# One query tile of the last head group beside every FFN block instead of every second, and the output projection ahead of hidden chunk 18 instead of 36

## What was changed

The list of steps beside the FFN blocks is rewritten: every block `n` below 32 gets one tile (96 + n), where before every even block below 64 got one. The up matmuls are cut in two halves of 8, with the three parts of the last tile's transposes ahead of, between and behind the halves; values follow every even block up to 32. The output projection moves from ahead of block 72 to ahead of block 36 (`OP` is in chunks of two blocks), weights are signed one a block instead of two every second block, and the loads of the last heads' keys and values move with their tiles. Beside the projections, the third part of the transposes moves from matmul 20 to 18 of a slot and the values from 26 to 23.

```diff
-OP = 36
+OP = 18
@@ beside_projections
-            for part, m in enumerate((2, 10, 20)):
+            for part, m in enumerate((2, 10, 18)):
                 at[4 + 28 * (j + 1) + m] = ("t", j, part)
     for p in range(47):
-        at[4 + 28 * (2 * p + 2) + 26] = ("av", p)
+        at[4 + 28 * (2 * p + 2) + 23] = ("av", p)
@@ beside_gate
     for n in range(2 * FC):
         if n == 2 * OP:
             steps.append(("out",))
-        j = 96 + n // 2
-        if n % 2 == 0 and n < 64:
+        j = 96 + n
+        if n < 32:
             steps += [("g", n, 0, 8), ("s", j), ("g", n, 8, 16)]
         else:
             steps.append(("g", n, 0, 16))
-        if n == 64:
+        if n == 32:
             steps.append(("last",))
-        if n <= 65:
-            steps += [("t", j - 1, 0), ("u", n), ("t", j - 1, 1)] if n % 2 == 0 else [("t", j - 1, 2), ("u", n)]
-            if n % 2 == 1 and j % 2 == 0:
-                steps.append(("av", (j - 2) // 2))
+        if n <= 32:
+            steps += [("t", j - 1, 0), ("u", n, 0, 8), ("t", j - 1, 1), ("u", n, 8, 16), ("t", j - 1, 2)]
         else:
-            steps.append(("u", n))
+            steps.append(("u", n, 0, 16))
+        if n in range(0, 33, 2):
+            steps.append(("av", 47 + n // 2))
@@ tensor: up(n) becomes up(n, k0, k1), with the waits at k0 == 0
@@ vector
-                if step[0] == "u":
+                if step[0] == "u" and step[3] == DC:
...
-                    if n == 2 * OP:
+                    if n == 64:
                         for s in range(8):
                             e.wait_ge(s_sst[s], 64)
@@ scalar
-                    if n % 2 == 0 and n < 64:
-                        exponentials(96 + n // 2)
-                    if n % 2 == 1 and nsigned != NWO:
-                        next_sign()
+                    if n < 32:
+                        exponentials(96 + n)
+                    if nsigned != NWO:
                         next_sign()
@@ gpsimd, behind load_weights(n)
-                if n == 24:
+                if n == 16:
                     load_keys(14)
-                elif n == 28:
+                elif n == 19:
                     load_values(14)
-                elif n == 40:
+                elif n == 24:
                     load_keys(15)
-                elif n == 44:
+                elif n == 27:
                     load_values(15)
```

More of the change, by code:

```diff
@@ L415, in gate, with up @@
                     mm.then_inc(s_g, 1)
-            def up(n):
+            def up(n, k0, k1):
                 hc, qb = divmod(n, 2)
                 ld = gate_load(hc) + 1
[L420 to L424, removed]
+                if k0 == 0:
+                    if qb == 0:
+                        e.wait_ge(s_sign, signs_through(ld))
+                    if n > 0:
+                        e.wait_ge(s_gate, n)
+                for k in range(k0, k1):
                     w0 = ws_col(ld % 8) + k * 128
@@ L427, in up @@
                                   start=(k == 0), stop=(k == DC - 1))
-                mm.then_inc(s_u, 1)
+                if k1 == DC:
+                    mm.then_inc(s_u, 1)
             def output_projection():
@@ L477, in _ @@
                 elif step[0] == "u":
-                    up(step[1])
+                    up(*step[1:])
                 elif step[0] == "s":
```

## The computation

```python
xn = _layernorm(x)                                   # x: (2, 4096, 2048)
# attention
q = (x @ Wq).reshape(b, s, H, Dh)                    # k and v in the same way
scores = jnp.einsum('bqhd,bkhd->bhqk', q, k)
scores = jnp.where(mask, -jnp.inf, scores)           # diff < 0 or diff >= 2048
attn = softmax(scores / sqrt(Dh))
ctx = jnp.einsum('bhqk,bkhd->bqhd', attn, v); s = ctx @ Wo
# FFN, 8192 hidden
xq = activation_quant(rms_norm(x))
g = silu(xq @ sign(W_g).T); u = xq @ sign(W_u).T
f = (g * u) @ sign(W_d).T
x = x + s * silu(f)
```

## Baseline

| what | before |
|---|---|
| time, median of 3 runs | 2706.57 us (2705.88 to 2707.34) |
| profiled execution, its own time | 2706.54 us |
| span of its slowest core, from first to last instruction | 2704.8 us (cores 2698.6 to 2704.8) |
| mean granted TensorE clock, by core | 0.994 to 0.996 |
| TensorE matmul busy | 2617.5 us (97%) |
| ScalarE, VectorE busy | 1151.1 us (43%), 941.3 us (35%) |
| chain of waits, share of TensorE | 90% |

### One profiled run, no edit

One profiled execution on the slowest core, in us unless ns is written; L12 is line 12 of the kernel. 1 busy time (PEld: TensorE's weight loads), 2 busy tenths in 40 slices (PEclk: granted clock), 3 DMA queues, 4 the chain that ended last, 5 costly groups with the idle time before them and its releaser, 6 DMA issues.

```text
span 2704.8 us, 38002 instructions; the slowest of 8 cores (2698.6 to 2704.8 us)
## 1 busy us (share of the span) xinstructions
PE 2617.5 (97%) x14720; PEld 1314.9 (49%) x14720; DVE 941.3 (35%) x1674; ACT 1151.1 (43%) x1041; POOL 147.0 (5%) x272
## 2 busy tenths in 40 slices
PE   4899999999999999999999999999999999999998
PEld 2444455555555555555555555444444444444443
DVE  3374355555555555544433433111111010101011
ACT  4576344444444444555555555202333333233331
POOL 0000000000000000000000000000000000000000
PEclk9999999999999999999999999999999999999999
DMA  7654514131331433533444333676444447486681
GB/s 191 168 156 115 161 53 104 57 100 61 75 92 36 106 77 88 137 87 69 86 77 89 68 65 65 134 144 130 78 78 78 75 74 145 89 156 131 118 167 44
DMA packets 98461, 272.00 MB, mean 101 GB/s; under 512 B 8560, under 2 KB 41328, under 8 KB 93552
## 3 DMA queue, kind: packets, MB, share of 16 engines
q0 software_dynamic: 37568, 163.60, 32.3%
q1 hardware_dynamic: 57264, 80.82, 10.0%
q10 hardware_dynamic: 3456, 25.17, 3.2%
HBM read 349.24 MB, written 54.53 MB: 149 GB/s over the span
## 4 chain that ended last, share of the span: by engine, by line
PE 90%; DVE 3%; DMA 3%; issue 2%; ACT 1%; ACTq 0%; DVEq 0%; SPq 0%
PE pa L426 16%; PE pa L412 16%; PE pa L320 12%; PE sc L503 10%; PE pa L317 9%; PE pav L347 5%; PE pav L390 4%; PE pa L503 4%; PE sc L340 4%; PE sc L444 3%; DMA AR<-x_tm 2%; PE pav L503 2%; PE sc L320 2%; PE sc L317 2%; PE pa L444 1%
## 5 line engine op out<-in xcount | busy, mean ns | idle before, releaser
L788 ACT ACTIVATE AR<-AR 128x2048 bf16<-128x2048 bf16 x192 | 359.0, 1903 | 331.9 <-DMA AR<-wd 234.7
L412 PE MATMUL pa<-AR 128*128 128x512 bf16 x2048 | 468.1, 379 | 2.1 <-DVE AR L594 1.1
L426 PE MATMUL pa<-AR 128*128 128x512 bf16 x2048 | 462.9, 379 | 1.9 <-DVE AR L658 1.9
L782 ACT COPY AR<-pav 128x1024 bf16<-128x1024 bf16 x190 | 192.3, 1012 | 463.1 <-PE pav L347 463.1
L320 PE MATMUL pa<-AR 128*128 128x512 bf16 x1536 | 366.3, 379 | 0.9 <-ACT AR L720 0.9
L613 DVE CUSTOM_DVE_ANT_0 sc<-sc,MASK 128x1920 f32<-128x1920 f32 x128 | 277.2, 2165 | 105.3 <-PE sc L340 105.2
L426 PEld LDWEIGHTS pa<-AR 128*128 128x128 bf16 x2048 | 197.5, 98 | 232.1 <-issue 2.4
L412 PEld LDWEIGHTS pa<-AR 128*128 128x128 bf16 x2048 | 196.8, 98 | 228.6 <-issue 3.0
L503 PE MATMUL sc<-AR 128*128 128x512 bf16 x1280 | 286.7, 379 | 0.0
L658 DVE TENSOR_TENSOR AR<-pa,SIL 128x512 bf16<-128x512 f32 x128 | 88.6, 692 | 565.6 <-PE pa L426 553.9
L317 PE MATMUL pa<-AR 128*128 128x512 bf16 x1152 | 274.5, 379 | 0.0
(11 more groups left out here) (83 smaller groups left out, 1951.9 us busy)
## 6 DMA issues: line engine op xcount, KB each, us to landing
AR<-wg POOLq DMA_DIRECT2D x64, 512.0 KB, 6.5
AR<-wu POOLq DMA_DIRECT2D x64, 512.0 KB, 8.6
AR<-wd POOLq DMA_DIRECT2D x64, 512.0 KB, 6.1
AR<-x_tm ACTq DMA_DIRECT2D x16, 1024.0 KB, 6.5
d_v<-AR SPq DMA_DIRECT2D x24, 512.0 KB, 2.9
d_k<-AR SPq DMA_DIRECT2D x24, 512.0 KB, 6.6
AR<-d_k POOLq DMA_DIRECT2D x16, 768.0 KB, 6.8
AR<-d_v POOLq DMA_DIRECT2D x16, 768.0 KB, 7.6
```

The lines of the kernel that those rows point to most:

```text
L412: mm = e.matmul(BANK[6], AR[:, w0:w0 + 128], tokens(0, qb, k), start=(k == 0), stop=(k == DC - 1))
L426: mm = e.matmul(BANK[7], AR[:, w0:w0 + 128], tokens(0, qb, k), start=(k == 0), stop=(k == DC - 1))
L782: e.copy(AR[:, c0 + r0 * 128:c0 + r1 * 128], PT[:, 0:(r1 - r0) * 128]).then_inc(s_pt, 1)
L788: e.sign(AR[:, w0:w0 + 2048], AR[:, w0:w0 + 2048]).then_inc(s_sign, 1)
```

## On the chip

The kernel now needs 0.94% more time.

The changed kernel takes 2732.66 us, the kernel before 2706.95 us beside it. These are medians of four executions each, 25.7 us apart; one of each four ran 9% and 14% longer (in the changed kernel's, one die had a lower granted clock), and without it the medians are 2731.70 and 2706.57 us, 25.1 us apart, which is how all ratios here are formed. The ratio is 1.0094, with a 95% interval of 1.0079 to 1.011: the changed kernel is 0.9% slower.

The account below looks back on a forecast made before the run. TensorE was taken to set the time where the change acts; 2706.6 - 3 + 21.5 + 10.5 + 2 gave 2737 to 2738 us. It predicted 2737 us, 8 times in 10 between 2722 and 2746, with a 0.91 chance of slower.

Parts of the forecast that it names:

- Where TensorE is never idle, a denser weave can only add gaps: FFN stage: no matmul group waited in 400 us; the change removes no TensorE work, so only fills or makes gaps.
- The gap ahead of the values: Even FFN blocks: values wait for the last transpose's eviction behind the gate product, 1.3 us at 17 blocks, +21.5 us.
- The short waits of the second transposes: Second transposes wait for a copy that the longer maximum delays, about 0.07 us in 32 blocks: +2 us.
- The projection stage: Projection slots: 15.3 us of normalization waits stay but for 1 us; 0.1 us saved in each of 24 other slots: -3 us.
- The wait for the context: Ahead of the output projection: context there at about 1743, where TensorE would want it at 1732: +10.5 us.

## Looking back

### Why the prediction was right

The main cause of the measured loss of 25.7 us is that the values now stand right behind the last transpose that they read, at the end of every second FFN block. TensorE stood still there for 1.17 us in 13 blocks and 1.28 us in four, about 20 us in all. Of 1.17 us, 0.63 is the round trip to VectorE and back, and 0.54 is a queue: the 0.21 us copy of the transpose stood behind the 0.69 us gate product. With VectorE's order of these two swapped and nothing else, the gap fell to 0.63 us and the stage by 9.2 us. With the values moved behind the first half of the next gate matmuls the stage fell by 15.1 us. With that and the output projection two chunks later, the kernel took 2710.1 us against 2706.9 before the change, so these two account for nearly all of the loss.

- **Where TensorE is never idle, a denser weave can only add gaps.** The prediction began with that, from a stage in which no group of matmuls waited. It held: the 36 FFN blocks that no longer stand ahead of the output projection saved nothing, as they come behind it.
- **The gap ahead of the values, forecast at 1.3 us and 21.5 us in all.** It measured 1.17 us, or 1.28 in one of four, about 20 us in all. The durations read from the kernel before were right: 0.27 us from the last matmul to the product, 0.61 in it, 0.21 in the copy, 0.14 instead of the assumed 0.25 us back to TensorE. The Trainium skill, in PSUM — Partial Sum Buffer, "Engine vs sequencer instructions", says that "ScalarE/VectorE/GpSimdE queues are strict FIFO"; the runs agree. In the changed kernel the product began 0.27 us behind the last up matmuls and the copy only behind it; with the copy put first, the product began 0.49 us behind them, right behind the copy, though VectorE had been idle for 1.09 us ahead of the copy.
- **The short waits of the second transposes, forecast at 2 us.** On core 7 they were 0.02 us in most blocks and 0.37 in two, 1.3 us in all. With the 20 us they make the 21.9 us that the attention work grew (92.4 to 114.3 us on core 7), where the two forecast terms sum to 23.5.
- **The projection stage, forecast at -3 us.** It measured -3.2 us on core 7 (869.8 to 866.6) and -3.4 on core 5. The 15.3 us of waits for the normalization stayed at 15.2: the eviction of a projection unit holds that normalization back, and it stayed in its place. What went were gaps of 0.12 us in the other slots with values, where the context copy had stood ahead of the normalization: about 24 before, and 6 of 0.05 us or less after.
- **The wait for the context, forecast at 10.5 us.** This is the term that was mis-sized: the context's last store (8.2 us) and its load (23.1) were put end to end as the kernel before showed them on one core, three blocks ahead of the output projection. The wait grew by 3.8 us on core 7 (1.05 to 4.83) and was 3.7 to 5.8 us on seven cores, but 10.9 us on the slowest. Two errors lie in it, of opposite sign. The forecast took over 8.2 us for the last store of the context. Before, that store was issued 1.9 us behind two weight loads (1711.4 and 1709.5); now it came 11 us behind them (1502.7 and 1491.7) and landed in 1.8. And it took one core's load of 23.1 us for all cores'. The load took 21.7 to 23.1 us before but 21.2 to 28.8 us now, and the slowest core sets the time. On that core store and load took 1.8 + 28.8 = 30.6 us, where the forecast had 8.2 + 23.1 = 31.3: that the wait there, 10.9 us, came so near the forecast 10.5 is luck.
- **Two terms were missed, and cancel.** In the 15 us around the end of the wait on core 5 the mean granted clock was 0.73 of full (part of it at the 1.2 GHz level), some matmuls took 631 ns there and 634 on core 7 instead of 379, and the output projection took 1.3 to 2.7 us longer than its 107.7 (2.0 on core 7). With the output projection two chunks later both the wait and this loss were gone. The other way, the kernel before had VectorE wait 11.7 us for the last store of the attention output, ahead of the first gate product behind the output projection, and 1.9 us of it reached TensorE. The change waits for these stores only at block 64, and that wait is gone (2.0 us on core 7).

The sum on core 7 is -3.2 + 21.9 + 3.8 + 2.0 - 2.0 and 0.6 us of an earlier stage: 23.1 us, against 31 forecast, and 6.7 of the 8 us between them are the wait for the context. On core 5, where that wait was 10.9 us, the loss was 29.6 us, near the forecast by the luck just told; but core 5 had ended at 2700.3 us before and core 7 at 2704.8, so the slowest cores of the two kernels lie 25.1 us apart, and the timed medians 25.7.

The store wait that the change removed, in the kernel before on core 7: VectorE in order of time, and what it cost TensorE.

```profile
1864.11 0.69 DVE L674 COPY AR<-pa 128x512 f32<-128x512 f32 x1 [0.17 <-PE pa L444]
1876.53 0.69 DVE L658 TENSOR_TENSOR AR<-pa,SIL 128x512 bf16<-128x512 f32 x1 [11.73 <-DMA d_s<-AR]
```

```profile
PE pa L426 <- DVE AR L658: 1.9, 1, 1.9
```

The two new waits did not simply add up. Moving the values alone took off only about 7 us, moving the output projection alone 7.9, both 22.6. With the values moved, core 0 ended 20.0 us earlier at 2707.2, while core 1 waited 13.0 us for the context and ended at 2723.6: the gain came whole only where the load was short enough. The values' move also left the load 16.6 us instead of 18.3 before the output projection asked for it.

Why the same 4 MB load took 19.8 us on one core and 32.2 on another is open in part. The traces show one thing that goes with it: GpSimd issues two pairs of weight loads (1 MB a pair as written) beside it, 3 to 6 us and 17 to 21 us behind its start. Of the changed kernel, first core 5, then core 2, what the weights' queue moved while the context landed (packets, MB, share of the 16 DMA engines' time):

```profile
q0 software_dynamic: 558, 2.05, 42.8%
```

```profile
q0 software_dynamic: 304, 1.11, 35.5%
```

Core 5's load took 28.8 us with both pairs beside it, core 2's 21.2 us with little more than one. It is so in all six profiles: where the load took up to 24.3 us, 1.05 to 1.41 MB of weights landed beside it, and where it took 28.8 us or more, 2.05 to 2.10 MB. With the values moved, both pairs came 1.7 us sooner behind the load's start, and in the two profiles with that edit 13 of 16 loads took over 24.5 us, against 7 of 24 in the other three kernels after the change. No run moved the weight loads away, so how much of the spread is theirs is not shown, nor why cores of one kernel differ. The Trainium skill, in HBM Reference, "Specifications (TRN2)", says that a pair of cores shares the memory's bandwidth; no run here shows it, as none moved one core's load away from its neighbour's.

### What to carry to other kernels

Where an engine that must never wait reads what another has just produced, go through the second engine's own list up to that product: here one 0.69 us step ahead of a 0.21 us one cost 0.54 us every time, on top of a round trip of 0.63, and both could be priced from the kernel before. Put the reader half a block later, or the short copy first. When a stage is moved towards a large transfer, size the margin by the slowest core and the longest landing, not by the one that the page shows, and look at what is issued just ahead of each small store and beside each long load.

### What the runs showed that was not expected

- A single idle stretch of 3.7 to 15 us in front of the output projection cost mostly 1.2 to 2.7 us more in clock: on core 0 of the changed kernel, which waited 5.4 us, the stage took 109.9 us, against 107.7 before. The price did not follow the length: 2.7 us behind a wait of 4.0 on core 6, 1.3 behind 10.9 on core 5. In two cases (waits of 2.4 and 4.0 us, with the copy put first) it cost nothing.
- The 4 MB load of the context landed in 21.7 to 23.1 us on all cores of the kernel before, and in 19.8 to 32.2 us in the kernels after it, on different cores in each.
- The last 128 KB store of the context took 8.2 us on core 7 (6.2 to 9.6 over the cores) when it was issued 1.9 us behind two weight loads, and 1.7 to 1.8 us in the changed kernel, issued 11 us behind them. No run moved this alone.
- While the context landed, up to 2.1 MB of weights landed beside it on the cores where it took longest, and about 1.1 MB where it took least.
